# A GNN layer on one core: bias banks opened ahead, products moved at the turn from nodes to edges, and a shorter head of the variance chain

**Trace summary.** One profiled execution on the slowest core, in us unless ns is written; L12 is line 12 of the kernel. 1 busy time (PEld: TensorE's weight loads), 2 busy tenths in 40 slices (PEclk: granted clock), 3 DMA queues, 4 the chain that ended last, 5 costly groups with the idle time before them and its releaser, 6 DMA issues.

```text
span 741.2 us, 14415 instructions
## 1 busy us (share of the span) xinstructions
PE 555.4 (75%) x3647; PEld 413.8 (56%) x3647; DVE 566.3 (76%) x2578; ACT 481.0 (65%) x1155; POOL 612.7 (83%) x651
## 2 busy tenths in 40 slices
PE   3999999999999999999899999999999300000000
PEld 3778887887888888888556655656656200000000
DVE  8999999999999999999799999999999400000001
ACT  5898898999999999999577777777777000000000
POOL 4888888888888888888578888888888888888884
PEclk9999999999999999999999999999999655555555
DMA  8799999999999999995666666667666544434432
GB/s 315 261 333 332 337 343 329 348 335 343 333 343 337 335 348 335 333 349 193 168 107 116 115 115 116 123 115 123 115 115 109 73 35 36 35 35 35 35 32 21
DMA packets 79308, 147.41 MB, mean 199 GB/s; under 512 B 9624, under 2 KB 60493, under 8 KB 66991
## 3 DMA queue, kind: packets, MB, share of 16 engines
q1 hardware_dynamic: 44574, 121.26, 46.7%
q0 software_dynamic: 34704, 25.85, 25.0%
HBM read 69.67 MB, written 77.40 MB: 198 GB/s over the span
## 4 chain that ended last, share of the span: by engine, by line
PE 49%; DVE 18%; POOL 17%; issue 10%; ACT 2%; DMA 2%; DVEq 1%; SPq 0%; POOLq 0%; ACTq 0%
PE ps L480 22%; POOL out_dram L409 17%; PE ps L463 14%; DVE eqs L986 7%; PE ps L471 6%; DVE stat L969 3%; PE ps L495 2%; PE ps L560 2%; PE ps L544 2%; DVE stat L880 2%; DMA out_dram<-xdst,sidx 1%; ACT hne L714 1%; DVE xs L1012 1%; PE ps L553 1%; DVE xs L875 1%
## 5 line engine op out<-in xcount | busy, mean ns | idle before, releaser
L409 POOL DMA_INDIRECT out_dram<-xdst,sidx x196 | 304.7, 1554 | 67.7 <-issue 53.1
L661 ACT ACTIVATE hn<-xs,chain 128x128 f32<-128x128 f32 x539 | 232.0, 486 | 2.3 <-DVE chain L867 2.3
L372 POOL DMA_INDIRECT xdst<-x_dram,dst_i x196 | 192.0, 979 | 33.0 <-issue 33.0
L480 PE MATMUL ps<-lw_sb,hT 128*128 128x128 f32 x1568 | 212.0, 278 | 0.0
L480 PEld LDWEIGHTS ps<-lw_sb,hT 128*128 128x128 f32 x1568 | 191.0, 192 | 3.8 <-issue 0.8
L880 DVE BATCH_NORM_STATS2 stat<-xs 128x6 f32<-128x128 f32 x776 | 176.8, 274 | 0.0
L875 DVE TENSOR_TENSOR xs<-ps,xs 128x512 f32<-128x512 f32 x196 | 134.1, 684 | 6.0 <-PE ps L480 1.1
L463 PE MATMUL ps<-ident,hn 128*128 128x128 f32 x784 | 126.7, 284 | 12.9 <-ACT hn L661 12.1
L366 POOL TENSOR_SCALAR hn<-xs,chain 128x128 f32<-128x128 f32 x245 | 110.6, 455 | 16.3 <-DVE chain L867 8.8
L463 PEld LDWEIGHTS ps<-ident,hn 128*128 128x128 f32 x784 | 85.3, 142 | 63.1 <-issue 52.2
L986 DVE SCALAR_TENSOR_TENSOR eqs<-ps,srcg,before 128x384 bf16<-128x384 f32 x192 | 114.3, 606 | 0.1
(11 more groups left out here) (112 smaller groups left out, 517.6 us busy)
## 6 DMA issues: line engine op xcount, KB each, us to landing
xs<-x_dram SPq DMA_DIRECT2D x48, 1024.0 KB, 7.4
out_dram<-xs SPq DMA_DIRECT2D x48, 1024.0 KB, 5.2
y_dram<-xdst SPq DMA_DIRECT2D x49, 256.0 KB, 2.6
xs<-attr_t_dram SPq DMA_DIRECT2D x49, 100.0 KB
xdst<-x_dram,dst_i POOLq DMA_INDIRECT x196
out_dram<-xdst,sidx POOLq DMA_INDIRECT x196
xs<-x_dram SPq DMA_DIRECT2D x2, 512.0 KB, 4.5
out_dram<-xs SPq DMA_DIRECT2D x4, 256.0 KB
```

The lines of the kernel that those rows point to most:

```text
L372: nc.gpsimd.indirect_dma_start(xdst[:, t, :], None, x, bass.IndirectOffsetOnAxis(ap=dst_i[:, t:t + 1], axis=0)).then_inc(gathered_early if ...
L409: nc.gpsimd.indirect_dma_start(out, bass.IndirectOffsetOnAxis(ap=sidx[:, t:t + 1], axis=0), xdst[:, t, :], None, compute_op=ALU.add).then_ ...
L480: last = nc.tensor.matmul(ps[:, QUADS + q, k * P:(k + 1) * P], hT[:, q, k * P:(k + 1) * P], lw_sb[:, :], start=(q % 2 == 0 and k == 0), st ...
L661: last = nc.scalar.activation(hn[:, q, k, :], xs[:, s, t, :], ACT.Identity, bias=chain[:, s, 7, t:t + 1], scale=chain[:, s, 6, t:t + 1])
```

**Starting point.**

| what | value |
|---|---|
| measured, median of three runs | 744.32 us (743.77 to 745.16) |
| profiled execution | 742.87 us, span 741.2 us |
| GpSimd (POOL) busy | 612.7 us, 83% |
| VectorE (DVE) busy | 566.3 us, 76% |
| TensorE (PE) busy | 555.4 us, 75% |
| ScalarE (ACT) busy | 481.0 us, 65% |
| GpSimd, 196 gathers (L372) | 192.0 us busy, mean 979 ns |
| GpSimd, 196 scatters (L409) | 304.7 us busy, mean 1554 ns |
| GpSimd, first and last scatter start | 360.1 us, 728.2 us |

**Computes.**

```python
h = jnp.maximum(_layernorm(x, axis=-1), 0.0)
W = jax.nn.relu(edge_attr @ mlp_w1 + mlp_b1) @ mlp_w2 + mlp_b2
messages = W * h[dst]
agg = jax.ops.segment_sum(messages, src, num_segments=h.shape[0])
h_new = h + agg
return x + h_new @ lin_w + lin_b
```

**Change tried.** TensorE: the bias product always opens its bank, and never closes one. Banks are opened two at a time by `open_banks`, for quads 2 and 3 behind the product of quad 1 and for quads 0 and 1 of the next batch behind the product of quad 3. A product is announced to VectorE right behind its last matmul. In the edge stage the product of group 2 is moved from edge step 3 into edge step 2, and ScalarE's copy of it likewise. VectorE: the chain's head has two operations where it had three, the two sums being one strided operation; at the turn `message(1, 1)` stands ahead of the bookkeeping of group 1, and the statistics of group 4 stand behind it, no longer between the clash comparisons.

```diff
-            def bias(b, q, opens):
-                if opens and (not isinstance(b, int) or b):
-                    pe.wait_ge(added[q], b)
-                if isinstance(b, int) and b == LAST and q == QUADS - 1:
-                    pe.wait_ge(clash_ready, 1)
-                return nc.tensor.matmul(ps[:, QUADS + q, :], ones3[:, :],
-                                        lb_sel[:, :, :].rearrange("p t f -> p (t f)"),
-                                        start=opens, stop=not opens, skip_group_check=True)
+            def open_banks(b, q):
+
+                for k in range(q, q + 2):
+                    if not isinstance(b, int) or b:
+                        pe.wait_ge(added[k], b)
+                    nc.tensor.matmul(ps[:, QUADS + k, :], ones3[:, :], lb_sel[:, :, :].rearrange("p t f -> p (t f)"),
+                                     start=True, stop=False, skip_group_check=True)
 
             def lin(b, q):
                 pe.wait_ge(relu_done[q], b + 1)
-                if q % 2 == 0 and (not isinstance(b, int) or b):
-                    pe.wait_ge(added[q], b)
                 for k in range(QUAD):
                     last = nc.tensor.matmul(ps[:, QUADS + q, k * P:(k + 1) * P], hT[:, q, k * P:(k + 1) * P],
-                                            lw_sb[:, :], start=(q % 2 == 0 and k == 0), stop=(q % 2 == 1 and k == QUAD - 1),
-                                            skip_group_check=True)
-                if q % 2 == 0:
-                    bias(b, q, False).then_inc(lin_done[q], 1)
-                    bias(b, q + 1, True)
-                else:
-                    last.then_inc(lin_done[q], 1)
+                                            lw_sb[:, :], start=False, stop=(k == QUAD - 1), skip_group_check=True)
+                last.then_inc(lin_done[q], 1)
...
                 lin(b, 0)
                 turn(b, 3)
                 lin(b, 1)
+                open_banks(b, 2)
                 turn(b + 1, 0)
                 lin(b, 2)
                 turn(b + 1, 1)
                 lin(b, 3)
-
+                open_banks(b + 1, 0)
...
-            def edge_step(g, gm, more, lin_before=True):
+            def edge_step(g, gm, more, lin_before=True, lin_own=False):
...
                     rows(g + 1, (gm + 1) % RING)
+                if lin_own:
+                    e_lin(g, gm)
...
             lin(LAST, 1)
+            pe.wait_ge(clash_ready, 1)
+            open_banks(LAST, 2)
             lin(LAST, 2)
...
             for g in range(2, RING + 2):
-                edge_step(g, g % RING, True, g > 2)
+                edge_step(g, g % RING, True, g > 3, g == 2)
...
-                if g > 2:
+                if g > 3:
                     y_rows(g - 1)
+                elif g == 2:
+                    y_rows(2)
...
-                    nc.vector.tensor_tensor(c(1), st[:, :, 1], st[:, :, 4], ALU.subtract).then_inc(done, 1)
-                    nc.vector.tensor_tensor(c(2), st[:, :, 2], st[:, :, 5], ALU.add).then_inc(done, 1)
-                    nc.vector.tensor_tensor(c(0), st[:, :, 1], st[:, :, 4], ALU.add).then_inc(done, 1)
+                    nc.vector.scalar_tensor_tensor(out=c(2), in0=st[:, :, 1], scalar=1.0, in1=st[:, :, 4],
+                                                   op0=ALU.mult, op1=ALU.subtract).then_inc(done, 1)
+                    nc.vector.scalar_tensor_tensor(out=chain[:, h, 0:2, lo:lo + n].rearrange("p r t -> p t r"),
+                                                   in0=st[:, :, 1:3], scalar=1.0, in1=st[:, :, 4:6],
+                                                   op0=ALU.mult, op1=ALU.add).then_inc(done, 1)
...
             for k in range(QUAD):
                 clashes(1, 1, k)
-                e_bn(4, 0, k)
             add_quad(LAST, LAST % XSLOTS, 3)
+            message(1, 1)
             put_off()
             sources(3, 3)
             target()
-            message(1, 1)
+            for k in range(QUAD):
+                e_bn(4, 0, k)
             for k in range(QUAD):
                 e_bn(5, 1, k)
```

More of the change, by code:

```diff
@@ L506, in node_step @@
                 lin(b, 3)
+                open_banks(b + 1, 0)
+            pe.wait_ge(lin_b_ready, QUAD - 1)
+            open_banks(0, 0)
             turn(0, 0)
             turn(0, 1)
-            pe.wait_ge(lin_b_ready, QUAD - 1)
             pe.wait_ge(loaded, PREP)
@@ L514, in _ @@
             lin(0, 1)
+            open_banks(0, 2)
             turn(0, 3)
@@ L519, in _ @@
             lin(0, 3)
+            open_banks(1, 0)
             with pe.Fori(0, ROUNDS) as i:
@@ L821, in chain_steps @@
             def chain_steps(n, h, b, done, var_sem, sd_sem, rstd_sem, lo=0):
-                STEPS = 8
+                STEPS = 7
                 def after(k):
@@ L830, in halves @@
                 def halves():
-                    nc.vector.tensor_tensor(c(1), st[:, :, 1], st[:, :, 4], ALU.subtract).then_inc(done, 1)
-                    nc.vector.tensor_tensor(c(2), st[:, :, 2], st[:, :, 5], ALU.add).then_inc(done, 1)
-                    nc.vector.tensor_tensor(c(0), st[:, :, 1], st[:, :, 4], ALU.add).then_inc(done, 1)
+                    nc.vector.scalar_tensor_tensor(out=c(2), in0=st[:, :, 1], scalar=1.0, in1=st[:, :, 4],
[3 more added lines that the diff above has]
+                                                   op0=ALU.mult, op1=ALU.add).then_inc(done, 1)
                 def between():
                     after(1)
-                    nc.vector.scalar_tensor_tensor(out=c(3), in0=c(1), scalar=float(D // 4), in1=c(1),
+                    nc.vector.scalar_tensor_tensor(out=c(3), in0=c(2), scalar=float(D // 4), in1=c(2),
                                                    op0=ALU.mult, op1=ALU.mult).then_inc(done, 1)
                 def total():
-                    after(4)
-                    nc.vector.scalar_tensor_tensor(out=c(4), in0=c(2), scalar=float(D * EPS), in1=c(3),
+                    after(3)
+                    nc.vector.scalar_tensor_tensor(out=c(4), in0=c(1), scalar=float(D * EPS), in1=c(3),
                                                    op0=ALU.add, op1=ALU.add).then_inc(var_sem, 1)
@@ L851, in newton1, with newton2 @@
                 def newton1():
+                    after(4)
+                    nc.vector.scalar_tensor_tensor(out=c(2), in0=c(1), scalar=1.0, in1=c(1),
+                                                   op0=ALU.mult, op1=ALU.mult).then_inc(done, 1)
+                def newton2():
                     after(5)
-                    nc.vector.tensor_tensor(c(2), c(1), c(1), ALU.mult).then_inc(done, 1)
-                def newton2():
-                    after(6)
                     nc.vector.scalar_tensor_tensor(out=c(3), in0=c(2), scalar=-0.5 / D, in1=c(4),
@@ L860, in newton3 @@
                 def newton3():
-                    after(7)
+                    after(6)
                     nc.vector.scalar_tensor_tensor(out=c(6), in0=c(3), scalar=1.5, in1=c(1),
@@ L865, in shift @@
                 def shift():
-                    after(8)
+                    after(7)
                     nc.vector.scalar_tensor_tensor(out=c(7), in0=c(0), scalar=-0.5, in1=c(6),
```

**Forecast.** The prediction took GpSimd to bound both the node stage (gain 0) and the scatters. Start 0.4, group 1 0.4 and group 2 1.3 us sum to 2.1 us, so 744.3 - 2.1 = 742.2 us, range 740.2 to 744.2 us.

**Effect.** The kernel now needs 0.57% less time.

The kernel after takes 740.62 us (median of six runs, 740.41 to 740.76), where the kernel before, beside it, took 745.16 us (six runs, 743.77 to 745.4): a ratio of 0.9943, 95% interval 0.9930 to 0.9956, that is 4.2 us less (3.3 to 5.2 us, by the interval). The forecast time of 742.2 us was 1.6 us too long, within its range; the forecast gain of 2.1 us was half of the real one. The profiled executions differ by less than the medians, 742.87 us before and 740.59 us after.

What follows compares the result with a forecast made beforehand.

Steps and rivals of the forecast that it cites:

- the two gaps: GpSimd's waits before the scatters of groups 1 and 2: 2.9 us lost, 0.4 and 1.3 us forecast to be saved.
- GpSimd paces the node stage: The 50 node batches: GpSimd's loop of 6.96 us sets the pace, so savings on TensorE and VectorE count 0.
- The feared other side: At the turn: moved statistics and group 2's product make group 3 late for its scatters, 745.9 us; slower had chance 0.05.
- the start: First scatter, 5.24 us late on the first edge product: moving the bias pair of 0.60 us ahead saves 0.4 us.
- slack that the trace doesn't show: Node stage: if GpSimd's pace held hidden slack, the gain would be more than 2.1 us; no size given.

**Why the forecast had the right sign and half of the size.**

**The main cause of the measured 4.2 us** is that GpSimd, which paces both stages, starts its scatters sooner after its last gather and waits less between the first of them: 1.75 us less from the last gather to the first scatter, and 0.42 + 1.23 = 1.65 us less ahead of groups 1 and 2, together 3.4 us. Each part was taken alone: with only the bias banks opened in pairs the first scatter moved from 6.19 to 4.45 us behind the last gather and the kernel took 742.18 us against 744.4 us; with only the turn's reordering the two gaps shrank by 0.47 and 1.16 us and the kernel took 742.82 us against the same 744.4 us, 1.6 us less in the quicker group of its runs and 1.5 us less in the slower one. Both together, without the shorter chain, had the first scatters of the full change to 0.15 us.

**Right: GpSimd paces the node stage, and operations saved on VectorE and TensorE buy nothing there.** In the trace after, TensorE has 4.6 us of idle time in 240 us where it had 0.2, and the batches come no quicker (7.01 us for 6.97 us, means over the stage). With one normalisation taken from GpSimd a batch fell to 6.90 us and the kernel to 736.46 us (740.01 us beside it, with banks and turn changed). That was tried on the kernel after only. In the kernel before TensorE was full as well, 239.85 us of 240; that GpSimd paced it there too rests on its idle time, all of which was its own issue. With the banks and the turn changed and the old chain head the batches took 7.00 us, so the shorter head saved nothing there. Alone it had five runs with a median 1.0 us below that of the quicker group of the kernel before, which is not explained.

**Right: the two gaps.** 0.4 us was forecast for group 1, as VectorE's message comes sooner, and 1.3 us for group 2, as its product no longer waits for the next edge step; 0.42 and 1.23 us came. The trace shows both steps: TensorE's wait for the message of group 1 fell from 1.31 to 0.84 us, and the product of group 2 started at 372.24 us, not at 375.81 us. The feared other side, that the moved work makes group 3 late, did not come: its first scatter follows 0.31 us after the scatter before it.

**Mis-sized: the start.** The forecast took 0.4 us off it, for the pair of bias products moved ahead of the first edge products. The pair was worth 0.67 us on TensorE. The rest, 1.11 us, was not in the sum at all: TensorE now turns quad 2 of the last batch 4.38 us ahead of GpSimd's last gather, not 3.27 us. At the end of the stage, where GpSimd waits for the product of the first edges, this distance is on the path. What TensorE gains in the node stage was counted at nothing, as lying off the path there; that was true of its pace and false of its place.

Why TensorE moved up is not settled. Idle time of TensorE goes with it: with one normalisation taken from GpSimd TensorE had none (240.00 us busy in 240) and the distance fell to 2.53 us, with TensorE's code unchanged. But idle time alone isn't enough: with only the turn changed TensorE was busy for 238.35 us of the 240, not 239.85 us, and the distance stayed at 3.25 us. What the three traces with paired banks and all five normalisations share is 4.4 us, with about 5 us of idle time.

**Missed: the node stage of the kernel before has more than one rhythm.** The forecast took its 6.96 us a batch, from one trace, as the pace of that stage. The kernel with only the turn changed has the same node code and ran it at 7.04 us a batch in its profiled execution, with the last gather 2.6 us later, and GpSimd waited for nobody there either. Runs of the kernel before fall in two groups 2.0 us apart, 14 of 29 at 742.9 to 743.7 us and 13 at 745.0 to 745.9 us; both of its traces are of the quicker group, so that its slower group runs at 7.04 us a batch is argued from the kernel with only the turn changed. With the banks opened in pairs there is one group only (twelve runs within 1.0 us, the full change six within 0.35 us), at about 7.01 us a batch. So against the trace of the quicker group the last gather came 0.8 us later (354.75 for 353.92 us), and against the trace at 7.04 us a batch it came about 1.8 us sooner (for 356.50 us). The profiled execution of before (742.87 us) is of the quicker group and its median beside the kernel after (745.16 us) of the slower one, which is why the medians differ by 4.5 us and the profiled executions by 2.3 us.

Where the two rhythms differ is visible in GpSimd's normalisations. The group in the node stage (100 to 340 us: busy, mean ns of one), before, then with only the turn changed, then after:

```profile
L366 POOL TENSOR_SCALAR hn<-xs,chain 128x128 f32<-128x128 f32 x172 | 76.9, 450 | 5.4
```

```profile
L366 POOL TENSOR_SCALAR hn<-xs,chain 128x128 f32<-128x128 f32 x171 | 78.6, 462 | 5.4
```

```profile
L366 POOL TENSOR_SCALAR hn<-xs,chain 128x128 f32<-128x128 f32 x171 | 77.4, 458 | 5.4
```

Five a batch, 12 ns longer each, make 0.06 us, most of the 0.08 us between 6.96 and 7.04 us. A like lengthening shows on VectorE with the banks alone, where its square of the inverse starts 0.19 us ahead of a pair of GpSimd's normalisations, and takes 0.49 us:

```profile
245.61 0.49 DVE L852 TENSOR_TENSOR chain<-chain 128x16 f32<-128x16 f32 x1
```

```profile
245.80 0.90 POOL L366 TENSOR_SCALAR hn<-xs,chain 128x128 f32<-128x128 f32 x2
```

In the trace before it started 0.49 us into that pair, ran beside it, and took 0.15 us:

```profile
245.46 0.88 POOL L366 TENSOR_SCALAR hn<-xs,chain 128x128 f32<-128x128 f32 x2
...
245.95 0.15 DVE L853 TENSOR_TENSOR chain<-chain 128x16 f32<-128x16 f32 x1
```

The Trainium skill states, under "SBUF — State Buffer", section "Who interferes with whom", that a VectorE instruction with two inputs in SBUF contends with a GpSimd instruction that reads SBUF. The chain's operation here is of that kind. Its 0.49 us agrees; its 0.15 us in the middle of GpSimd's pair doesn't, so overlap alone doesn't make it longer. That the two rhythms are two phases of VectorE's chain against GpSimd's loop is one reading of the rows. No run here set the phase by itself, so it isn't shown, and neither is the reason why the paired banks leave one rhythm only.

**The sum.** From group 2 to the last scatter the kernel after gives back 0.62 us (350.93 us for 350.31 us; 0.37 us of it is one scatter that waited 0.65 us). Against the trace of the quicker group that makes 3.4 - 0.8 - 0.6 = 2.0 us, and the last scatter came 1.95 us sooner (726.29 for 728.24 us). Against the slower group it would be 3.4 + 1.8 - 0.6 = 4.6 us, an estimate, as that group has no trace. Four of the six runs of before beside the kernel after were of the slower group, and the measured 4.2 us (3.3 to 5.2) lies between the two. So some 3.4 us come from the turn, and the rest of the gain depends on which group the kernel before falls in; the forecast named slack that the trace doesn't show as a way to a larger gain, but put no number on it. That the time stayed in the range, 0.4 us above its lower end, with the start taken too small and the two groups left out, is partly luck.

**What to carry to other kernels.**

When one engine paces a stage, the others' savings don't shorten it, but they can change how far ahead of or behind it they stand, and where the next stage's first product comes from one of them, that distance is time. The reverse holds too: ending the pacing engine's stage 5.9 us sooner gave only 3.5 us at the next stage's start, as the other engine didn't follow. Read that distance as a difference of two starts, not as a share of busy time. When two engines are both full to within a per cent, look at the single runs of the kernel before, not at one trace: if they fall in groups, a change can gain by leaving only one of them. The gaps that the pacing engine spends waiting for another engine's product were the terms of the sum that came out best here.

**What the runs showed of the hardware that was not expected.**

TensorE's granted clock can fall in the middle of a kernel whose other executions keep it. In the execution of 752.42 us of the kernel with only the shorter chain TensorE was busy for 3.69 us of the five up to 370 us; then the clock went from 1.00 to 0.50 (0.64 is the mean of the stretch in which it fell), and 8 us were lost. The kernel before has the same busy time there and kept its clock:

```profile
365.00:370.00 5.00, 3.69 (x22) 2.56 (x22) 2.60 (x13) 2.79 (x7) 3.03 (x3) 1.00 0.73 159
```

Runs of that length with a lower mean clock came in 6 of 12 with the shorter chain alone, in 1 of 29 of the kernel before on the same chip and 3 of 15 on another, and in none of the 46 runs of the kernels that had the banks or the turn changed (6 of the full change, 12 and 12 of each alone, 11 of both, 5 with GpSimd relieved). The Trainium skill states under "TensorE: Matmul & The Clock Gate", section "Part 1: The HAM clock gate (the "warmup" mystery)", that the engine's clock is gated by how busy it has been and has two levels; the fall to 0.50 behind the turn's idle time agrees, though the equal 3.69 us don't tell the execution that fell from the one that didn't. Why it came so often with the shorter chain, and whether the changed banks and turn keep it away, was not tried.
